# Head transposes inside the V projection, cumulative sums between the halves of the output projection

### What does this kernel compute?

```python
values = jnp.einsum('bnw,hwa->bhna', x, value_weight)
cross, diag, extra = (cexp(cross), cexp(diag), cexp(extra))   # cross: + p1, each a projection of x on 16 heads
p2e = cexp(p2)
num = jnp.cumsum(cross * values, axis=2) * p2e * extra + values * diag
den = jnp.cumsum(cross, axis=2) * p2e * extra + diag
out = num / den
return jnp.einsum('bhna,hwa->bnw', out, output_weight)
```

### What does the change do?

TensorE's order in a chunk is changed; no instruction is added or dropped. In chunk 1 the heads stay behind the whole V projection. The turn of the next chunk's tokens, between the V projection and the output projection, stays where it is.

```diff
-    def out_project(c):
-        for half, (bank, done) in enumerate((("pX", "o_a"), ("pCR", "o_b"))):
-            for j in range(8):
-                if half == 0 and (j == 0 or j >= 4):
-                    e.wait_ge(S["oTe"], 8 * c + max(4, j + 1))
-                m = e.matmul(T[bank], ...
-            m.then_inc(S[done], 1)
+    def out_project(c, half):
+        bank, done = (("pX", "o_a"), ("pCR", "o_b"))[half]
+        for j in range(8):
+            if half == 0 and (j == 0 or j >= 4):
+                e.wait_ge(S["oTe"], 8 * c + max(4, j + 1))
+            m = e.matmul(T[bank], ...
+        m.then_inc(S[done], 1)
...
         key_sums(c)
         if c > 0:
             carry_on(c - 1)
-        val_proj(c, 4, 8)
+        val_proj(c, 4, 6)
+        if c > 1:
+            heads_turn(c - 1)
+        val_proj(c, 6, 8)
         if c == 1:
             e.wait_ge(S["wga"], 64)
             for half in range(2):
                 mod_rows("ga", half, T["pX"] if half == 0 else T["pCR"]).then_inc(S["ga_mm"], 1)
             e.wait_ge(S["ga_ev"], 2)
-        if c > 0:
-            heads_turn(c - 1)
+            heads_turn(0)
         if c + 1 < NCH:
             turn(c + 1)
-        cumulate(c)
         if c == 1:
             e.wait_ge(S["folded"], 8)
         if c > 0:
-            out_project(c - 1)
+            out_project(c - 1, 0)
+        cumulate(c)
+        if c > 0:
+            out_project(c - 1, 1)
...
     heads_turn(NCH - 1)
-    out_project(NCH - 1)
+    out_project(NCH - 1, 0)
+    out_project(NCH - 1, 1)
```

More of the change, by code:

```diff
@@ L1249, in cumulate @@
         e.matmul(T["pCB"], T["Ub"], T["cvB"], start=(c == 0), stop=True, skip_group_check=True).then_inc(S["cum"], 1)
-    def out_project(c):
-        for half, (bank, done) in enumerate((("pX", "o_a"), ("pCR", "o_b"))):
-            for j in range(8):
-                if half == 0 and (j == 0 or j >= 4):
-                    e.wait_ge(S["oTe"], 8 * c + max(4, j + 1))
-                m = e.matmul(T[bank], T["outT"][:, j * 128:(j + 1) * 128],
-                             T["OWb"][:, j * 1024 + half * 512: j * 1024 + half * 512 + 512],
-                             start=(j == 0), stop=(j == 7))
-            m.then_inc(S[done], 1)
+    def out_project(c, half):
[3 more added lines that the diff above has]
+                e.wait_ge(S["oTe"], 8 * c + max(4, j + 1))
+            m = e.matmul(T[bank], T["outT"][:, j * 128:(j + 1) * 128],
+                         T["OWb"][:, j * 1024 + half * 512: j * 1024 + half * 512 + 512],
+                         start=(j == 0), stop=(j == 7))
+        m.then_inc(S[done], 1)
     e.wait_ge(S["consts_pool"], 64)
```

### What does the profiler show before the change?

One profiled execution on the slowest core, in us unless ns is written; L12 is line 12 of the kernel. 1 busy time (PEld: TensorE's weight loads), 2 busy tenths in 40 slices (PEclk: granted clock), 3 DMA queues, 4 the chain that ended last, 5 costly groups with the idle time before them and its releaser, 6 DMA issues.

```text
span 938.6 us, 15200 instructions; the slowest of 8 cores (934.0 to 938.6 us)
## 1 busy us (share of the span) xinstructions
PE 751.0 (80%) x4600; PEld 375.9 (40%) x4674; DVE 508.1 (54%) x1361; ACT 417.6 (44%) x800; POOL 89.4 (10%) x142
## 2 busy tenths in 40 slices
PE   0744688989999999996147686779979999999995
PEld 0722344545555555553023232234334444444442
DVE  3346757777787787787677888887330020100010
ACT  1212246767787875555465545467113400133000
POOL 6111000010000000002111111111202000100001
PEclk9998889999999999999578989899979999999998
DMA  8999992279999991006102365546694002300113
GB/s 171 171 207 207 231 173 71 88 180 113 113 114 113 112 113 26 2 2 105 42 34 81 126 198 191 191 139 227 216 277 163 1 2 44 45 2 1 20 25 45
DMA packets 32977, 102.78 MB, mean 110 GB/s; under 512 B 5377, under 2 KB 6657, under 8 KB 32386
## 3 DMA queue, kind: packets, MB, share of 16 engines
q0 software_dynamic: 17728, 58.99, 40.0%
q1 hardware_dynamic: 14978, 42.80, 12.9%
q10 hardware_dynamic: 192, 0.02, 0.0%
HBM read 108.34 MB, written 46.14 MB: 165 GB/s over the span
## 4 chain that ended last, share of the span: by engine, by line
PE 59%; DVE 14%; issue 13%; ACT 5%; DMA 5%; POOL 1%; DVEq 1%; another core or an unknown queue 1%; ACTq 0%; POOLq 0%
PE pX L1388 6%; PE pCR L1388 6%; PE pVA L1214 6%; PE pX L1256 6%; PE pVB L1216 6%; PE pCR L1256 6%; DMA WVb<-WV 5%; PE pCB L1404 3%; PE pVB L1404 3%; PE pVA L1403 3%; PE pCA L1403 3%; ACT ob L505 3%; DVE p1s L659 1%; PE pT L1186 1%; DVE h2x L1017 1%
## 5 line engine op out<-in xcount | busy, mean ns | idle before, releaser
L1216 PE MATMUL pVB<-WVb,hT 128*128 128x512 bf16 x256 | 99.4, 388 | 0.5 <-issue 0.3
L1214 PE MATMUL pVA<-WVb,hT 128*128 128x512 bf16 x252 | 98.5, 391 | 0.4 <-DVE big L1001 0.3
L1256 PE MATMUL pX<-OWb,ob 128*128 128x512 bf16 x256 | 62.0, 386 | 14.7 <-DVE OWb L898 14.1
L1388 PE MATMUL pX<-OWb,x 128*128 128x512 bf16 x251 | 61.7, 386 | 2.0 <-DVE OWb L1141 1.6
L1151 DVE TENSOR_TENSOR h<-pVA,Rb 128x512 f32<-128x512 f32 x4 | 2.8, 692 | 109.0 <-PE pVB L1406 109.0
L1388 PE MATMUL pCR<-OWb,x 128*128 128x512 bf16 x249 | 60.9, 384 | 0.4
L1256 PE MATMUL pCR<-OWb,ob 128*128 128x512 bf16 x256 | 60.5, 379 | 0.0
L647 ACT ACTIVATE WVb<-pX,hcol 128x512 bf16<-128x512 f32 x16 | 11.0, 687 | 98.1 <-PE pX L1388 98.1
L505 ACT ACTIVATE ob<-pX,bvF 128x128 bf16<-128x128 f32 x128 | 36.5, 368 | 37.3 <-PE pX L1242 37.3
L1256 PEld LDWEIGHTS pX<-OWb,ob 128*128 128x128 bf16 x256 | 25.1, 99 | 45.9 <-issue 16.8
L956 DVE SCALAR_TENSOR_TENSOR big<-x,nm,Rb 128x1024 bf16<-128x1024 f32 x32 | 40.9, 1277 | 0.6 <-DVE nm L938 0.4
(11 more groups left out here) (335 smaller groups left out, 1795.9 us busy)
## 6 DMA issues: line engine op xcount, KB each, us to landing
x<-x_in SPq DMA_DIRECT2D x32, 512.0 KB, 12.4
d_hw<-hw POOLq DMA_DIRECT2D x8, 2048.0 KB, 89.2
y<-x SPq DMA_DIRECT2D x32, 512.0 KB, 5.0
x<-d_hw POOLq DMA_DIRECT2D x8, 2048.0 KB, 14.2
x<-wmod POOLq DMA_DIRECT2D x24, 512.0 KB, 52.4
d_h<-ob SPq DMA_DIRECT2D x16, 256.0 KB, 2.3
WVb<-WV POOLq DMA_DIRECT2D x4, 512.0 KB, 40.1
OWb<-OW POOLq DMA_DIRECT2D x4, 512.0 KB, 71.1
```

The costliest lines, as they stand in the source:

```text
L1214: e.matmul(T["pVA"], T["hT"][:, j * 128:(j + 1) * 128], T["WVb"][:, j * 1024: j * 1024 + 512], start=(j == 0), stop=(j == 7))
L1216: m = e.matmul(T["pVB"], T["hT"][:, j * 128:(j + 1) * 128], T["WVb"][:, j * 1024 + 512: (j + 1) * 1024], start=(j == 0), stop=(j == 7))
L1256: m = e.matmul(T[bank], T["outT"][:, j * 128:(j + 1) * 128], T["OWb"][:, j * 1024 + half * 512: j * 1024 + half * 512 + 512], start=(j == ...
L1388: m = e.matmul(T["w1ps"][b % 2], T["v_hw1b"][:, at: at + 128], T["hTg"][j][:, s * 512:(s + 1) * 512], start=(s == 0), stop=(s == 7))
```

### How long did it take before?

| | us |
|---|---|
| time, median of 3 runs (range) | 945.97 (945.32 to 947.58) |
| the profiled execution: its time | 940.45 |
| the profiled execution: span of the slowest core | 938.6 |
| busy in the span: TensorE matmul / VectorE / ScalarE | 751.0 / 508.1 / 417.6 |
| attention chunks from 207.16 to 429.70, in the chain that ended last: one chunk | 10.1 |
| a chunk with modulation matmuls (168.74 to 180.57 in the same chain) | 11.8 |
| a half of the output projection in that chain (8 matmuls) | 1.73 |

### What did the forecast say?

VectorE's loop was to become the limit: 9.3 us plus 0.9 of heads, with later sums 10.3 us a chunk, 0.2 worse over 23 chunks, +4 us net with modulation chunks' wins and losses; 950 us predicted, range 942 to 956.

### Did it help?

Slower: a run takes 0.70% more time than it did.

The changed kernel is slower: 952.93 us against 945.32 us, medians of 5 runs each. The ratio of the undisturbed runs is 1.0070, 95% interval 1.0048 to 1.0091, which is +6.6 us. (Two of its five runs, at 1004 and 1009 us, were disturbed and are left out of the ratio.)

The account below looks back on a forecast made before the run.

Parts of the forecast that it names:

- VectorE's loop as the new limit: Steady chunks: the loop gates, exp, key sums, V projection, VectorE's block sets the pace, 10.3 us a chunk, net +4 us.
- TensorE's wait at the sums: Steady chunks, 207 to 430 us: TensorE idles 0.56 us ahead of the cumulative sums; 20 waits, 11.1 us, at most removable.
- TensorE's new idle time: After the change TensorE would wait at the key sums; no size given.
- the loop over VectorE: Gates to next gates: own length 9.3 us before, 10.2 us with 0.9 us of heads, no longer under the present pace.
- the slack before: In the 10.12 us loop before: 0.42 us at the gates and 0.36 us between exp and key sums.
- 0.1 us of semaphore delay: Between exp and key sums before: estimated 0.1 us of the 0.46 us there is semaphore delay, not slack.
- The late sums: Cumulative sums after half the output projection: 3.3 us against 3.0, so VectorE waits 0.1 to 0.3 us more a chunk.
- the plain term: Steady chunks: 10.3 us a chunk, 0.2 worse over 23 chunks, +4 us.
- Chunks with modulation: Some six chunks of 11.8 us: 1.7 us more TensorE work hides the second loop, so they win 0.5 us each.
- two or three with statistics on VectorE: Among the chunks with modulation: these would lose as much as the others win, 0.5 us each.
- Losses in chunk 1: Early losses in chunk 1 would fall into the wait for modulation weights; no size given.
- The rival named beforehand: VectorE's loop closes in 9.8 us, TensorE keeps most of its 0.56 us, kernel takes 937 us; chance of faster 0.22.

### Why was the prediction right?

The forecast was 950 us, slower by some 4 us, with VectorE's loop as the new limit. Measured were 952.9 us and +6.6 us. The main cause stands as forecast. The sixteen head transposes take 0.89 us of TensorE and now stand between ScalarE's exp and the end of the V projection, in the loop gates, exp, key sums, V projection, VectorE's block, next gates. That loop is then as long as TensorE's old pace, so taking away TensorE's wait at the cumulative sums won nothing, and what the late cumulative sums add on top is the loss. The number that shows it: with the sums moved forward by two matmuls and the heads left in place, a plain chunk takes 10.12 us, against 10.11 before the change. With half of the heads ahead of the key sums as well, it takes 9.72 us.

The size is another matter. Interval k below runs from the second half of `weighted` on VectorE in chunk k to the same in chunk k+1, in the mean of the 8 cores. The 22 steady intervals, 9 to 30, lost 4.6 us, but only 1.3 us of it in the 16 plain ones. 2.6 us came in the four where ScalarE also computes an rstd, a layer norm's reciprocal of the standard deviation, which the forecast did not have, and 0.7 us in two with a gap of open cause. Intervals 1 and 2 lost 1.6 us, intervals 3 to 7 won 1.8 and interval 8 lost 2.0. So the mechanism is right and the sum in part luck.

Point by point:

- What can be won in the steady stretch is TensorE's wait at the sums, put at 0.56 us a chunk. That the wait would go and TensorE's new idle time lie at the key sums is right: it is 0.4 us a chunk there. The size was misread. On a core whose record has every matmul the wait was 0.34 us (20 waits, 6.8 us, and not 11.1). With the heads moved alone it was 1.23 us, which is 0.34 + 0.89.
- With 0.9 us of heads in it, the loop over VectorE would be 10.2 us long. Measured 10.12 us. The estimate took the slack before (0.42 and about 0.36 us) from 10.12 us and added the heads, which makes 10.23 us, 0.1 us too long. Of that, 0.06 us lie between the exp and the key sums. The estimate had 0.1 us of semaphore delay and left the matmul 0.22 us behind its load, as in a full stream (303.43 to 303.65 in the kernel before, below). After the change the load comes 0.23 us after the exp's end and the matmul 0.03 us behind the load.

```profile
303.65 0.17 PE L1229 MATMUL pTOT<-crbf,Ub 128*128 128x16 bf16 x1
```

- The late sums would make VectorE wait 0.1 to 0.3 us more, 10.3 us a chunk. In plain chunks it was 0.07 us and the chunk 10.19 us. The estimate counted 0.5 us for the turn of the next tokens, 1.7 for half an output projection and 1.1 for the sums, 3.3 us in all; the timeline after the change has 0.65, 1.53 and 0.92, which makes 3.10 (the turn's first load at 302.39, that of the output projection at 303.04, that of the sums at 304.57, VectorE's start on them at 305.49). The same stretch was 3.02 us before, counted from the first load of the heads, right behind the V projection's last. Over the 22 the mean was 227.3 / 22 = 10.33 us, but not for the reason given. In four of them ScalarE computes the rstd ahead of its copies of the heads, two small functions, 0.6 us. The first half of the output projection waits for the copies, the sums wait behind it, and VectorE behind them: 10.6 us, and 11.3 us where there are two. This term was missing. With the rstd moved behind the copies these chunks took 10.20 us. The right mean was thus partly luck: the plain term was too large by 0.1 us and the other left out.
- Chunks with modulation would win 0.5 us each, and two or three with statistics on VectorE lose as much. Intervals 3 to 7 won 1.8 us in all: 5 to 7 went from 11.89, 11.84 and 11.84 to 11.34, 11.60 and 11.34 us, interval 3 won 1.4 and interval 4 lost 0.9 us. The reason given for the losses does not fit: interval 3 has the statistics and won. Interval 4 has three passes for the scores on VectorE in place of one (4.1 us busy against 1.4 in interval 5), and VectorE came to the gates there without a wait even before; the 0.89 us of heads came on top, as they did with the heads moved alone (12.99 us too).
- Losses in chunk 1 would fall into the wait for modulation weights. Only in part: intervals 1 and 2 together lost 1.6 us, interval 1 alone 2.9 us. These hang on transfers and spread by several us between cores, so the size is uncertain.
- Interval 8 was not forecast and lost 2.0 us, 14.03 to 16.04. There VectorE works on the gain row while TensorE waits at the key sums, 4.40 us after the change against 2.93 before, since half an output projection less (1.73 us) stands behind the sums. The cores one by one show what the 2.0 us are. Before the change four of them took 13.26 us, with a granted clock of 1.00 behind the wait. The other four took 14.7 to 14.95 us: their granted clock over four us fell to about 0.6, a mean of the two levels 1.2 and 2.4 GHz, and matmuls of 512 columns came every 0.43 us and only later every 0.22 us. After the change all eight fell, and seven took 16.05 to 16.09 us. From 13.26 us the way is 0.89 for the heads (with the heads moved alone five cores took 14.15), 0.27 for VectorE's later start on the sums, and 1.65 for the slower clock. In the mean before, half of the cores had paid for the clock already, 0.77 us; so the mean lost 0.9 us to the heads, 0.3 to the late sums and 0.9 to the clock. The windows below show four us behind the wait (us, then busy time of TensorE, weight loads, VectorE, ScalarE and GpSimd, granted clock, DMA share, GB/s): cores 1 and 6 before, core 3 after. The Trainium skill, "TensorE: Matmul & The Clock Gate", section "What's actually happening", has this as a clock gate that halves the clock, from 2.4 to 1.2 GHz, after idling. The trace agrees in the two levels, by the spacing of 0.43 and 0.22 us; of the waits of 2.93 us only half were followed by the lower one.

```profile
200.14:204.14 4.00, 3.75 (x37) 2.39 (x37) 2.64 (x13) 3.20 (x8) 0.28 (x1) 1.00 0.40 132
...
201.00:205.00 4.00, 4.00 (x19) 1.69 (x19) 1.28 (x10) 2.14 (x3) 0.55 (x2) 0.61 0.45 144
...
204.55:208.55 4.00, 3.77 (x22) 2.13 (x23) 1.56 (x10) 2.42 (x4) 0.41 (x1) 0.57 0.46 140
```

The rival named beforehand, a loop of 9.8 us because stalled matmuls restart faster, had a mechanism that is there, but not of the needed size: the restart gave 0.19 us (0.03 behind the load in place of 0.22), a longer delay from the exp to the load took 0.13 of it back, and the loop came out 0.1 us shorter than computed, not 0.4.

Open: why interval 10 has its gap of 0.4 us, how the 1.6 us of intervals 1 and 2 divide between the change and the transfers, and what the 2.5 us are that the variant with a plain chunk of 9.72 us, 0.25% faster than the kernel before, lost ahead of the first and behind the last `weighted`.

### What carries over to other kernels?

A wait on the busiest engine can be filled by moving work to it, but ask which other loop the work now stands in: the heads filled a wait behind the V projection, and moved alone to between the exp that VectorE's gates feed and the values that VectorE waits for, they made the chunk longer by their full 0.89 us (10.11 to 11.01). TensorE took its matmuls in program order, so a place ahead of an instruction that will wait anyway (here the key sums) was free, and the place right behind it was not: eight transposes moved from the one to the other shortened the chunk from 10.19 to 9.93 us. Where two paths are within a tenth of a us, undoing either part alone misleads (here +23 us each against +7 for the pair); relieve both (here 9.72 us a chunk), and look at the odd chunks too, since 0.6 us of extra work on an engine that had time to spare costs once something urgent is queued behind its output (10.6 us in place of 10.2). Before a wait is taken as a prize, see that the record has the instruction that waited: here 0.56 us were 0.34.

### What did the runs show of the hardware?

- TensorE restarts fast after a wait, in the changed kernel at the key sums: the exp ended at 309.17 + 0.21 = 309.38, the weight load began at 309.61 and the matmul at 309.64. In a full stream the matmul began 0.22 us behind its load (303.43 to 303.65 in the kernel before).
- With all 8 cores at work, the slowest core of each profile, before and after, had a granted clock of 1.00 from 210 to 430 us, and 512-column matmuls came every 0.216 us. The Trainium skill, "TensorE: Matmul & The Clock Gate", section "Wait — 56ns, not 53.3ns?", gives 215.7 ns for 512 and 55.6 ns for 128 columns at 2.4 GHz. The trace agrees: sixteen head transposes took 301.74 - 300.85 = 0.89 us, which is 55.6 ns each.
- The Trainium skill, "TensorE: Matmul & The Clock Gate", section "Step-by-step: what each phase is for", says that matmuls stay in program order and only weight loads are pulled ahead. The trace agrees: in the 0.4 us at the key sums the rest of the V projection, whose operands were ready, did not start.
- A busy share can name the wrong engine. From 210 to 430 us TensorE was busy 209.97 of 220 us after the change and VectorE 169.01, yet TensorE waited every chunk and VectorE's loop set the pace. Before, on a core whose record has every matmul, it was 211.61; the slowest core, with 74 matmuls missing from its record, shows 207.32.
- The same instructions can meet another clock on another core. Behind the wait of 2.93 us in the kernel before, four cores kept a granted clock of 1.00 and four fell to about 0.6; behind 4.40 us after the change all eight fell, and it cost a core 1.65 us.
